# A 16-batch attention and feed-forward kernel: a tail of its own in place of the last two periods

### Which function is being tuned?

```python
xn = layernorm(x)
q, k, v = heads(xn @ Wq.T), heads(xn @ Wk.T), heads(xn @ Wv.T)    # 16 heads x 512 x 16
q = q * cos + rotate_half_interleaved(q) * sin
k = k * cos + rotate_half_interleaved(k) * sin
attn = softmax(einsum('bhnd,bhmd->bhnm', q, k) * 16 ** -0.5)
out = einsum('bhnm,bhmd->bhnd', attn, v)
y = x + out + tree_ffn(xn)        # the first layer (attention, fp4 feed-forward) comes ahead of it
```

### Which lines change?

The periods 15 and 16 are replaced by a `tail` in each engine's program. It keeps the order of pairs (one maximum pair and one exponential pair in each position, 53 positions with exponentials) and changes five things. The pairs of banks MX, EX and two of the three dense banks are taken in turn by maxima, exponentials and the turned maxima. The groups' values go in turn to two banks, the third dense bank and PV. Value products come three positions after their exponential's. For batch 15, SyncE's queue takes 16 of a group's 24 stacking DMAs and GpSimd's queue 8 (two of the three key parts). These DMAs wait for the products of batch 14's exponentials in the same group, where they waited for its value products and for the group ahead to have landed.

```diff
...
+MAX_BEFORE = (POSITIONS - OFF_MAX + 1) // 2
+EXP_BEFORE = (POSITIONS - OFF_EXP + 1) // 2
+PV_BEFORE = (POSITIONS - OFF_EXP - HG + HG - 1) // HG * 2
+PV_LATER = 3
+TAIL_GAP = 1
+TAIL_FROM = NBATCH - 2
+TAIL_GROUPS = [(b, g) for b in (TAIL_FROM, TAIL_FROM + 1) for g in range(NG)]
+def tail_max(i):
+    n = i + MAX_BEFORE
+    if n < PAIRS:
+        return TAIL_FROM, n
+    n -= PAIRS + TAIL_GAP
+    return (TAIL_FROM + 1, n) if 0 <= n < PAIRS else None
+def tail_exp(i):
+    q, k = divmod(i + EXP_BEFORE, PAIRS)
+    return (TAIL_FROM + q, k) if q < 2 else None
+def tail_pv(i):
+    n = i + EXP_BEFORE - PV_LATER
+    q, k = divmod(n, PAIRS)
+    return (TAIL_FROM + q, k) if PV_BEFORE <= n < 2 * PAIRS and k % 2 == 0 else None
+def tail_split(b, g):
+    return PAIRS * (b - TAIL_FROM) + GP * (g + 1) - MAX_BEFORE + TAIL_GAP * (b - TAIL_FROM)
+def tail_fin(b, g):
+    return PAIRS * (b - TAIL_FROM) + GP * (g + 1) - 2 + PV_LATER - EXP_BEFORE
+TAIL_POSITIONS = tail_fin(NBATCH - 1, NG - 1) + 3
+TAIL_USES, TAIL_USE = [], {}
+for _i in range(TAIL_POSITIONS):
+    _here = [("max", tail_max(_i)), ("exp", tail_exp(_i))] + [("nm", _z) for _z in TAIL_GROUPS if tail_split(*_z) + 1 == _i and _i > 0]
+    for _kind, _z in _here:
+        if _z:
+            TAIL_USE[_kind, _z] = len(TAIL_USES)
+            TAIL_USES.append((_kind, _z))
...
+        tail_pair = [MX[:, :, :], EX[:, :, :], dense_banks[:, 0:2, :]]
+        tail_value = [dense_banks[:, 2, :], PV[:, :]]
...
             period(NBATCH - 2, 0, 1, True, False, 0)
-            period(NBATCH - 1, 0, 1, False, False, 1)
-            period(NBATCH, 1, 1, False, False, 0)
+            tail()
...
+            def tail():
+                b = NBATCH - 1
+                for g in range(NG):
+                    wait_apart(sp, passed[0], (part1, b, 4, 4),
+                               (exp_filled, b - 1, PAIRS, GP * (g + 1)))
+                    for tens, which, q, blocks in ((QSd, Q_PART, 0, (0, 1, 2)), (KSd, K_PART, 1, (0,))):
+                        for blk in blocks:
+                            for e in range(2):
+                                for a in range(2):
+                                    r = HALF * a + blk * D + e * (D // 2)
+                                    sp.dma_start(tens[r:r + D // 2, 2 * g:2 * g + 2, :],
+                                                 parts_d[32 * g + a:32 * g + 32:2, which[blk], q, e, :])\
+                                        .then_inc(last_stacked[g], 16)
+                for b in (NBATCH - 2, NBATCH - 1):
+                    wait_apart(sp, passed[0], (y_done, b, NG, NG),
+                               (y_stored, b, 16, 16))
+                    sp.dma_start(out_view[b], y[:, b % 2, :, :]).then_inc(y_stored, 16)
...
+            def tail():
+                def take_pair(kind, b, k):
+                    n = TAIL_USE[kind, (b, k)]
+                    if n >= len(tail_pair):
+                        last, (c, j) = TAIL_USES[n - len(tail_pair)]
+                        if last == "max":
+                            wait_for(pe, max_read, c, PAIRS, j + 1)
+                        elif last == "exp":
+                            wait_for(pe, exp_done, c, PAIRS, j + 1)
+                        else:
+                            wait_for(pe, nm_copied, c, NG, j + 1)
+                    elif n == 0:
+                        wait_for(pe, max_read, TAIL_FROM, PAIRS, MAX_BEFORE)
+                    elif n == 1:
+                        wait_for(pe, exp_done, TAIL_FROM, PAIRS, EXP_BEFORE)
+                    else:
+                        wait_for(pe, read[0], NBATCH - 1, FILLS[0], FILLS[0])
+                        wait_for(pe, read[1], NBATCH - 1, FILLS[1], FILLS[1])
+                    return tail_at(kind, b, k)
+                for i in range(TAIL_POSITIONS):
+                    if tail_max(i):
+                        b, k = tail_max(i)
+                        if b == NBATCH - 1 and k % GP == 0:
+                            pe.wait_ge(last_stacked[k // GP], 16 * (STACKS - 8))
+                            pe.wait_ge(last_keys[k // GP], 16 * 8)
+                        max_products(take_pair("max", b, k), k)
+                    if tail_exp(i):
+                        b, k = tail_exp(i)
+                        if k % GP == 0:
+                            wait_for(pe, nm_stacked, b, 32 * NG, 32 * (k // GP + 1))
+                        exp_products(take_pair("exp", b, k), k)
+                    for b, g in TAIL_GROUPS:
+                        if i == tail_split(b, g) + 1 and i > 0:
+                            wait_for(pe, nm_split, b, 2 * NG, 2 * (g + 1))
+                            turn_max_into(take_pair("nm", b, g), g)
+                    if tail_pv(i):
+                        b, k = tail_pv(i)
+                        wait_for(pe, exp_done, b, PAIRS, k + 2)
+                        if k % GP == 0:
+                            g = k // GP
+                            if (b, g) == (TAIL_FROM, 2):
+                                wait_for(pe, read[2], NBATCH - 1, FILLS[2], FILLS[2])
+                            else:
+                                wait_for(pe, o_read, b, NG, g - 1)
+                        pv_products(tail_values(b, k // GP), k, b % 2)
+                    for b, g in TAIL_GROUPS:
+                        if i == tail_fin(b, g) + 2 and i > 1:
+                            wait_for(pe, o_copied, b, NG, g + 1)
+                            turn_out_into(tail_values(b, g))
...
+            def tail():
+                for i in range(TAIL_POSITIONS):
+                    if tail_exp(i):
+                        b, k = tail_exp(i)
+                        exp_pair(b, k, tail_at("exp", b, k))
+                    for b, g in TAIL_GROUPS:
+                        if i == tail_split(b, g) + 1 and i > 0:
+                            copy_max(b, g, tail_at("nm", b, g))
+                            stack_max(b, g)
+                        if i == tail_fin(b, g) + 1 and i > 0:
+                            copy_out(b, g, tail_values(b, g))
...
+            def tail():
+                for i in range(TAIL_POSITIONS):
+                    if tail_max(i):
+                        b, k = tail_max(i)
+                        max_pair(b, k, tail_at("max", b, k))
+                    for b, g in TAIL_GROUPS:
+                        if i == tail_fin(b, g) + 2 and i > 1:
+                            normalise(b, g, tail_values(b, g))
...
+            def stack_keys(b, g):
+                wait_apart(pool, passed[2], (part1, b, 4, 4),
+                           (exp_filled, b - 1, PAIRS, GP * (g + 1)))
+                for blk in (1, 2):
+                    for e in range(2):
+                        for a in range(2):
+                            r = HALF * a + blk * D + e * (D // 2)
+                            nc.gpsimd.dma_start(KSd[r:r + D // 2, 2 * g:2 * g + 2, :],
+                                                parts_d[32 * g + a:32 * g + 32:2, K_PART[blk], 1, e, :])\
+                                .then_inc(last_keys[g], 16)
+            def tail():
+                for i in range(TAIL_POSITIONS):
+                    for b, g in TAIL_GROUPS:
+                        if i == tail_split(b, g):
+                            split_max(b, g)
+                        if i == tail_fin(b, g) + 2 and i > 1:
+                            add_out(b, g, b % 2)
+                    for g in range(NG):
+                        if i == max(0, GP * (g + 1) - EXP_BEFORE + 1):
+                            stack_keys(NBATCH - 1, g)
```

More of the change, by code:

```diff
@@ L235, in program @@
         QSd, KSd, parts_d = QS[:, :, :].bitcast(F32), KS[:, :, :].bitcast(F32), parts[:, :, :, :, :].bitcast(F32)
-        bank = [ctx.enter_context(nc.psum_tensor(f"dense{i}", [P, SEQ], F32)) for i in range(NBANK)]
+        dense_banks = ctx.enter_context(nc.psum_tensor("dense", [P, NBANK, SEQ], F32))
+        bank = [dense_banks[:, i, :] for i in range(NBANK)]
         MX = ctx.enter_context(nc.psum_tensor("max", [P, 2, SEQ], F32))
@@ L264, in program @@
         stacked = sem("stacked")
+        last_stacked = [sem(f"last_stacked{g}") for g in range(NG)]
+        last_keys = [sem(f"last_keys{g}") for g in range(NG)]
         max_filled, max_read = sem("max_filled"), sem("max_read")
@@ L344, in program, with tail_at, tail_values, walk @@
         FIRST = -1
-        def walk(eng, period):
+        def tail_at(kind, b, k):
+            return tail_pair[TAIL_USE[kind, (b, k)] % len(tail_pair)]
+        def tail_values(b, g):
+            return tail_value[(NG * b + g) % 2]
+        def walk(eng, period, tail):
             period(FIRST, 1, 0, True, True, 1)
@@ L462, in period @@
                             sp.dma_start(out_view[b], y[:, (par + back) % 2, :, :]).then_inc(y_stored, 16)
-            walk(sp, period)
+            walk(sp, period, tail)
             sp.wait_ge(y_stored, 16 * (NBATCH + 1))
@@ L695, in max_pair @@
             def max_pair(b, k):
```

(62 more changed lines are left out.)

### What does the profiler show before the change?

The page is one execution under the profiler, slowest core; times in us unless marked ns, Lnnn a source line. Parts: engine busy times, 40 slices in busy tenths (PEclk is TensorE's granted clock), DMA queues, the critical chain, the costliest instruction groups (busy, mean ns, idle before and its releaser), DMA issues.

```text
span 2147.9 us, 35380 instructions
## 1 busy us (share of the span) xinstructions
PE 1923.3 (90%) x11030; PEld 1255.7 (58%) x11030; DVE 1418.1 (66%) x2458; ACT 1067.3 (50%) x1661; POOL 939.5 (44%) x1022
## 2 busy tenths in 40 slices
PE   4968899999989899998989999898999989899776
PEld 3857565655756565665756556565656657565321
DVE  9547666766766666776667677666667767666641
ACT  3332554545455554645555464555546454554534
POOL 3554435354444535454444545444454543435100
PEclk7979899999999999999999999999999999999965
DMA  3001001001010100101010110101011010101010
GB/s 111 1 15 42 25 31 50 31 31 39 29 38 31 48 32 32 38 29 42 29 47 31 34 39 26 41 31 44 32 35 38 25 45 30 41 31 40 29 42 11
DMA packets 59821, 76.05 MB, mean 35 GB/s; under 512 B 13553, under 2 KB 34032, under 8 KB 59632
## 3 DMA queue, kind: packets, MB, share of 16 engines
q1 hardware_dynamic: 58864, 72.60, 9.8%
q10 hardware_dynamic: 768, 1.05, 0.2%
HBM read 13.83 MB, written 8.39 MB: 10 GB/s over the span
## 4 chain that ended last, share of the span: by engine, by line
PE 71%; DVE 10%; issue 4%; ACT 2%; SPq 1%; POOL 1%; DMA 0%; DVEq 0%; ACTq 0%; POOLq 0%
PE dense L308 11%; PE max L702 9%; PE dense L309 9%; PE dense L310 9%; PE pv L726 7%; DVE negm L1172 6%; PE exp L713 5%; PE dense L628 5%; PE dense L653 4%; PE dense L658 4%; PE dense L690 2%; PE dense L646 2%; PE dense L585 2%; SPq L441 1%; PE pv L742 1%
## 5 line engine op out<-in xcount | busy, mean ns | idle before, releaser
L1172 DVE TENSOR_REDUCE negm<-max 128x2 f32<-128x1024 f32 x512 | 625.5, 1222 | 375.4 <-PE max L702 373.1
L904 ACT ACTIVATE pe_buf<-exp 128x1024 f32<-128x1024 f32 x512 | 524.5, 1024 | 510.5 <-PE exp L713 501.8
L702 PE MATMUL max<-KS,QS 48*128 48x512 f32 x1024 | 257.9, 500 | 68.2 <-DVE negm L1172 47.3
L726 PE MATMUL pv<-pe_buf,V 128*17 128x512 f32 x2048 | 286.3, 632 | 1.9 <-ACT pe_buf L904 1.1
L702 PEld LDWEIGHTS max<-KS,QS 48*128 48x128 f32 x1024 | 98.7, 189 | 279.6 <-DVE negm L1172 144.9
L713 PE MATMUL exp<-QS,KS 50*128 50x512 f32 x1024 | 230.1, 444 | 16.6 <-ACT pe_buf L904 13.9
L1220 POOL TENSOR_TENSOR hv<-hv,rcp 128x704 f32<-128x704 f32 x64 | 88.8, 1387 | 291.5 <-DVE rcp L962 291.5
L1313 POOL TENSOR_TENSOR y<-y,fo 128x256 f32<-128x256 f32 x64 | 46.8, 731 | 334.1 <-DVE fo L1181 334.1
L308 PE MATMUL dense<-Wgu,qT 128*128 128x352 f32 x512 | 181.9, 355 | 1.1 <-DVE x L1025 1.1
L1224 POOL TENSOR_TENSOR hv<-hv,hc 128x704 f32<-128x704 f32 (+1 forms) x80 | 131.7, 1647 | 84.2 <-DVE hc L971 84.1
L309 PE MATMUL dense<-Wgu,qT 128*128 128x352 f32 x512 | 165.0, 322 | 0.0
(11 more groups left out here) (204 smaller groups left out, 3954.6 us busy)
## 6 DMA issues: line engine op xcount, KB each, us to landing
QS<-parts SPq DMA_DIRECT2D x768, 32.0 KB
KS<-parts SPq DMA_DIRECT2D x768, 32.0 KB
x<-in_L_attn_x SPq DMA_DIRECT2D x16, 512.0 KB, 4.1
out<-y SPq DMA_DIRECT2D x16, 512.0 KB, 3.0
QS<-nmT ACTq DMA_DIRECT2D x128, 8.0 KB
y<-in_L_attn_W_qkv SPq DMA_DIRECT2D x1, 768.0 KB, 8.0
pq<-in_L_ffn_w_down SPq DMA_DIRECT2D x1, 704.0 KB, 9.2
parts<-in_L_ffn_w_gate SPq DMA_DIRECT2D x1, 640.0 KB, 5.3
```

What stands on the lines that cost most here:

```text
L702: last = nc.tensor.matmul(MX[:, a, :], QS[r:r + KDATA, j, t * P:(t + 1) * P], KS[r:r + KDATA, j, :], start=True, stop=True)
L726: last = nc.tensor.matmul(PV[q:q + D + 1, :], V1[:, par, m, h, :], pe_buf[:, v % NE, :], start=(m == 0), stop=(m == T - 1))
L904: nc.scalar.activation(pe_buf[:, s:s + 2, :], EX[:, :, :], ACT.Exp, scale=D ** -0.5).then_inc(exp_done, 1)
L1172: nc.vector.tensor_reduce(negm[:, g % 2, t, a:a + 2], MX[:, :, :], AX.X, ALU.max, negate=True)\
```

### How fast was the old version?

| | |
|---|---|
| time, median of 3 (lowest to highest) | 2148.84 us (2148.1 to 2154.83) |
| the profiled execution's own time | 2149.73 us |
| its span in the trace | 2147.9 us |
| TensorE, VectorE, ScalarE, GpSimd busy in the span | 90%, 66%, 50%, 44% |
| mean granted TensorE clock | 0.945 |
| one maximum by VectorE (L1172), one exponential by ScalarE (L904) | 1222 ns, 1024 ns |

### Faster or slower?

New time over old: 0.9778, so faster.

| | before | after |
|---|---|---|
| time, median | 2150.15 us (4 runs, 2148.1 to 2154.83) | 2104.12 us (4 runs, 2103.08 to 2105.22) |
| ratio, 95% interval | | 0.9778 (0.9759 to 0.9798) |
| the profiled execution's own time, its span | 2149.73 us, 2147.9 us | 2105.22 us, 2103.4 us |
| mean granted TensorE clock | 0.945 | 0.961 |
| first maximum of the tail (position 0) | 2006.14 us | 2008.18 us |

The starts are counted back from the last product in TensorE's timeline. From position 0 to the last exponential's products the tail took 131.1 us before and takes 85.4 us now. That is 45.7 us, the whole gain of 46 us but for small differences: in these two traces the tail starts 2 us later than before and its end, behind the last exponential's products, is 1 us shorter (9.8 against 10.7 us). The 12 positions that hold exponentials alone (from position 40 to 52) went from 28.0 to 15.6 us.

What follows compares the result with a forecast made beforehand. It took bank hand-over and SyncE's stacking DMAs to bound the last 150 us. First group landing at 2020 us plus 86 us (54 + 16 + 4 + 12) gave 2106, plus 4 for GpSimd about 2110 us, range 2094 to 2130 us.

Steps and rivals of the forecast that it cites:

- Two things bound them: Tail positions before: TensorE waits for the reader after every pair; SyncE issues 24 stacking DMAs a group, groups 18.7 us apart.
- A position costs what its busiest engine does: Tail with three pairs in turn: TensorE 1.45 to 2.1 us, VectorE 1.22, ScalarE 1.02; 1.7 us taken.
- 54 us predicted for 32: Tail, after the first group of batch 15 lands: 32 positions with maxima were to take 54 us.
- TensorE's work at both clocks (1.45 and 2.1 us): TensorE's products per tail position: 0.45 us for each pass, half of 1.05 us for values; 1.45 us full clock, 2.1 half.
- Only the first group should be waited for: Batch 15's stacking: SyncE's 16 DMAs take 11.3 us; first group starts at 2004.7 us, lands about 2018 to 2020, position 9.
- GpSimd's DMAs, 4 us added: GpSimd's queue: a group's 8 DMAs take 5.7 us, or 11.3 at twice SyncE's price; splits queue behind, so 4 us added.
- The last group and the end, 16 + 4 + 12 us: Tail's end: 12 positions with exponentials alone 16 us, last group's turned maxima 4 us, last values and store 12 us.
- The strongest way to the other side: GpSimd's stacking: 3 us or more per DMA, 24 us a group, end at about 2160 us; chance of slower 0.04.

### Why was the prediction right, and which of its steps missed?

The kernel took 2104.12 us where 2110 us was predicted, with a range of 2094 to 2130 us.

**The main cause.** The three pairs of banks in turn are what the gain hangs on: with each pass on its own pair again and all else as changed, the kernel took 2154.85 us, no faster than before (ratio 1.001, 0.9994 to 1.0026). What they act through is mostly TensorE's clock. In the kernel before, the granted clock was 0.62 from 2043 us to the last exponential, between the two levels of 1.2 and 2.4 GHz and mostly at the lower one; after the change it was 1.00 from 2022 us on. When products that nobody reads filled TensorE's waits, the kernel in which each pass owns one pair took 2127.09 us in place of 2154.85 us, so 28 of the 51 us came back though it did more work. Over the first 34 positions, in which the filler held the clock at 1.00, it needed 69.6 us, against 93.3 us without filler and 59.6 us with the turns. About 24 of the 34 us are the clock, about 10 the hand-over itself. What the clock costs in the kernel before, with its old stacking, was not separated: with a product that nobody reads ahead of every pair there, the clock was 0.81 to 1.00 in most windows and the time 2167.08 us, longer by about the added work. The Trainium skill says in "TensorE: Matmul & The Clock Gate", section Part 1, that the throttled state is the default and that activity releases it; the run with filler agrees (0.59 over its positions without filler, 1.00 with it up to 2078 us).

**"Two things bound them", the banks and SyncE's stacking DMAs: the banks right, the stacking right only as the next limit.** In the kernel before TensorE stood idle for a stack twice, 1.4 and 1.2 us, and the new stacking without the turns brought nothing. The two limits stood close together: a group of DMAs started 19 to 22 us after the one ahead, and 8 positions took about 20 us. The second one shows once the turns are there: with the old stacking put back alone the kernel took 2122.01 us, so 18 of the 46 us need the new stacking. With the new waits but all 24 DMAs of a group on SyncE's queue it took 2119.41 us, so 15 of these 18 us are the second queue. The parts don't add up: undoing the turns costs 51 us, the stacking 18, the value banks with their later products 21 (2125.58 us), together 90 us of a gain of 46.

**"A position costs what its busiest engine does", taken as 1.7 us: the number held, the reason did not.** Two positions take 3.24 us at full clock by a chain through two engines: a maximum's products, VectorE's 1.22 us, the exponential's products that take over those banks, and 0.99 us until the value products are through. So a position took 1.62 us, 0.4 us more than either engine's work in it: TensorE's was 1.24 us, VectorE's 1.22 us. With the changes of group it is 53.3 us for 31 positions, 1.72 us each, against 54 us predicted for 32. The prediction priced TensorE's work at both clocks (1.45 and 2.1 us) and then took a value between them without asking which one would hold; that was the question that decided the result. Its 1.45 us also added up lengths that overlap: a product of 0.50 us is followed by the next one after 0.34 us. So that the 1.7 us came near is luck.

**"Only the first group should be waited for", in the tenth position (position 9, the first with maxima of batch 15) at 2018 to 2020 us: missed.** No group was waited for. This position came at 2024.68 us. The prediction had the tail start at about 2000 us, but it started at 2006.14 us before (2.5 us a position, not 2.6) and at 2008.18 us after, and the first positions after still ran at the lower clock (0.76 from 2008 to 2022 us). This made the end 5 us later than predicted.

**GpSimd's DMAs, 4 us added: missed.** Eight took 4.44 us, 0.56 us each, less than SyncE's 0.71 us, and the splits did not queue behind them. TensorE waited for GpSimd's splits twice, 1.4 us each, but each time the split stood behind an addition that waited for VectorE. These waits lie inside the other terms, so the term was 4 us too much. The strongest way to the other side, 3 us or more for each DMA, was five times what they took.

**The last group and the end, 16 + 4 + 12 us: too long by 7 us.** From the last maximum at 2077.97 us to the end of the span the kernel needs 25.4 us: 15.6 us to the last exponential's products, where 20 us were predicted, and 9.8 us for the last values and the store, where it was 12 us. The sum by what was measured is 2024.7 + 53.3 + 25.4 = 2103.4 us, the span, to which the execution's own time adds 1.8 us; the error of 5 us at the start and those of 11 us in these last two terms had opposite signs, so the total is nearer than its parts.

### What carries over to other kernels?

Where a stage shows TensorE busy but its granted clock low, shorter waits can be worth several times their length, since what follows runs at the higher level (here 34 us in 34 positions, of which about 10 us are the hand-over itself); read the length of one product in both traces before pricing a position, and decide which level the new schedule will hold. Two limits of nearly the same height have to go together, so an experiment that undoes one part alone says what the part is needed for, not what it adds. A third pair of banks shared in turn by two passes lets TensorE issue the next product ahead of the reader of the last one, which one pair for each pass never allows.

### What did the runs show of the hardware?

- GpSimd's queue issued a DMA of 32 KB in 0.56 to 0.59 us, SyncE's queue the same kind in 0.71 us, and GpSimd's landed 2.3 us after issue by the page. The Trainium skill gives in "DMA: Bandwidth & Descriptors", section Anatomy of one DMA, a fit of about 2.0 us and bytes over 436 thousand for a DMA issued by GpSimd, an estimate of 2.1 us here; the trace's 2.3 us is close to it.
- Added work made a kernel 28 us faster: two or three products that nobody reads, in each position in which TensorE would otherwise wait, took the granted clock from 0.59 to 1.00 in the stretch from 2008 to 2078 us (2154.85 us without them, 2127.09 us with them).
- TensorE was busy 76% of the time at a clock of 1.00 with the turns (54.48 of 72 us) and 76% at 0.59 with one pair for each pass (103.54 of 136 us): a schedule that waits a little at half clock looks as full as one that waits a little at full clock.
